# A two-stage attention network: the keys' norms from a split square, and what each engine does in which order

**Profile.** One profiled execution on the slowest core, in us unless ns is written; L12 is line 12 of the kernel. 1 busy time (PEld: TensorE's weight loads), 2 busy tenths in 40 slices (PEclk: granted clock), 3 DMA queues, 4 the chain that ended last, 5 costly groups with the idle time before them and its releaser, 6 DMA issues.

```text
span 4698.4 us, 120507 instructions
## 1 busy us (share of the span) xinstructions
PE 4510.0 (96%) x33712; PEld 3508.1 (75%) x33712; DVE 3649.2 (78%) x14136; ACT 3483.3 (74%) x11475; POOL 3714.6 (79%) x5602
## 2 busy tenths in 40 slices
PE   8999799999999999999999999999999999999997
PEld 5666577777777777777777777777777777777775
DVE  5666578888878888778887878888778888888885
ACT  4555477777777777777778777777777777777875
POOL 4444488888888888888888888888888888888885
PEclk9999899999999999999999999999999999999998
DMA  1000000000000000000000000000000000000000
GB/s 72 0 0 0 1 15 2 2 2 2 9 17 2 2 2 2 10 18 2 2 2 2 10 17 2 2 2 2 9 18 2 2 2 2 11 2 2 2 2 19
DMA packets 8896, 31.39 MB, mean 7 GB/s; under 512 B 704, under 2 KB 5568, under 8 KB 7232
## 3 DMA queue, kind: packets, MB, share of 16 engines
q1 hardware_dynamic: 8256, 23.92, 1.4%
HBM read 21.82 MB, written 2.10 MB: 5 GB/s over the span
## 4 chain that ended last, share of the span: by engine, by line
PE 64%; POOL 19%; issue 11%; DVE 4%; ACT 2%; POOLq 0%; DMA 0%; DVEq 0%; SPq 0%; ACTq 0%
POOL pp L1197 6%; PE TN L685 6%; POOL qkr L1224 6%; PE TN L554 6%; PE SS L586 4%; PE OO L662 4%; PE QY L570 4%; PE TN L687 3%; PE QY L634 3%; PE FF L647 3%; POOL qks L1213 3%; DVE qkx L855 3%; PE SS L589 3%; PE QY L571 3%; PE QY L572 2%
## 5 line engine op out<-in xcount | busy, mean ns | idle before, releaser
L1137 ACT ACTIVATE pp<-pp,nb 128x128 f32<-128x128 f32 (+1 forms) x3072 | 1234.6, 403 | 462.2 <-DVE nb L942 462.2
L1213 POOL TENSOR_TENSOR qks<-qkx,sinw 128x512 f32<-128x512 f32 x768 | 981.9, 1278 | 578.4 <-DVE qkx L855 565.5
L1224 POOL TENSOR_TENSOR qkr<-qkc,qks 128x512 f32<-128x512 f32 x768 | 985.9, 1284 | 3.9
L942 DVE CUSTOM_DVE_ANT_0 pp<-SS,cst,rq 128x128 f32<-128x128 f32 (+1 forms) x3072 | 940.5, 363 | 6.4 <-issue 3.8
L1197 POOL TENSOR_SCALAR pp<-pp,rec 128x160 f32<-128x160 f32 (+1 forms) x2304 | 867.0, 394 | 0.0
L854 DVE TENSOR_TENSOR qkc<-QY,cosw 128x512 f32<-128x512 f32 x768 | 530.1, 690 | 177.7 <-PE QY L572 165.2
L1072 ACT ACTIVATE pt<-TN 128x512 f32<-128x512 f32 x768 | 453.5, 590 | 227.1 <-PE TN L554 221.2
L1077 ACT ACTIVATE sq<-QY 128x512 f32<-128x512 f32 x768 | 457.3, 595 | 184.0 <-DVE qkx L855 183.6
L1137 ACT ACTIVATION_READ_ACCUMULATOR pp<-pp,nb 128x1 f32 x3072 | 574.7, 187 | 0.0
L855 DVE STREAM_SHUFFLE qkx<-QY 128x512 f32<-128x512 f32 x768 | 563.3, 733 | 0.0
L685 PE MATMUL TN<-sq,cst 128*128 128x256 f32 x1536 | 531.8, 428 | 5.8 <-ACT sq L1077 4.0
(11 more groups left out here) (154 smaller groups left out, 10623.2 us busy)
## 6 DMA issues: line engine op xcount, KB each, us to landing
wa<-in_attn_w SPq DMA_DIRECT2D x6, 1538.0 KB, 7.0
wf<-in_ffn_w SPq DMA_DIRECT2D x6, 512.0 KB, 3.6
wf<-in_ffn_w SPq DMA_DIRECT2D x6, 388.0 KB, 4.1
stream<-in_x SPq DMA_DIRECT2D x4, 512.0 KB, 12.3
out_y<-skip SPq DMA_DIRECT2D x4, 512.0 KB, 3.6
toep<-in_toeplitz SPq DMA_DIRECT2D x1, 1536.0 KB, 10.7
cst<-in_consts SPq DMA_DIRECT2D x1, 1296.5 KB, 7.5
wf<-in_ffn_w SPq DMA_DIRECT2D x6, 192.5 KB, 3.6
```

The lines of the kernel that those rows point to most:

```text
L942: last = v.tensor_tensor_reduce(pp[:, par, i, lo:hi], SS[:, i, lo:hi], cst[:, C_LOCAL + lo:C_LOCAL + hi], rq[:, par, k:k + 1], BIG, ALU.ad ...
L1137: last = a(pp[:, par, i, lo:hi], pp[:, par, i, lo:hi], ACT.Exp, bias=nb[:, par, k:k + 1], scale=-1.0, accum_out=psum[:, par, k:k + 1])
L1213: g.tensor_tensor(qks[:, p % 2, :], qkx[:, p % 2, :], sinw[:, :], ALU.mult).then_inc(qks_ready, 1)
L1224: g.tensor_tensor(qkr[:, par, :], qkc[:, par, :], qks[:, par, :], ALU.add).then_inc(qkr_ready, 1)
```

**Old kernel.**

| what | value |
|---|---|
| median of 3 runs | 4707.3 us (4704.55 to 4711.03) |
| the profiled execution | 4700.23 us, span 4698.4 us |
| TensorE, matmul | 4510.0 us busy (96%) |
| VectorE / ScalarE / GpSimd | 3649.2 (78%) / 3483.3 (74%) / 3714.6 us (79%) |
| chain that ended last | TensorE 64%, GpSimd 19%, issue 11%, VectorE 4%, ScalarE 2% |
| one step, from the start of its first QK product to the next one's | 3205.51 to 3210.85 us |
| VectorE in the step after that one | QK's last product starts at 3211.52; qkc starts at 3211.84, first minimum at 3213.53, the copy behind the last minimum at 3214.67 us |
| turning P's corner on VectorE (L835), per step | 238 ns |
| ScalarE's square of q and k (L1077, 128 x 512) | 595 ns, 768 times |

**Reference program.**

```python
def l2norm(t):
    return t / jnp.maximum(jnp.linalg.norm(t, axis=-1, keepdims=True), 1e-12)

def attn_layer(x, Wqkv, qs, ksc, Wo):
    qkv = x @ Wqkv
    q, k, v = (sh(q), sh(k), sh(v))            # [b, heads, n, 64]
    q = l2norm(q) * qs
    k = l2norm(k) * ksc
    q = q * cos * scale + rotate_half(q) * sin * scale
    k = k * cos * inv + rotate_half(k) * sin * inv
    out = local_attention(q, k, v)             # softmax over the window of 32 and the one before
    return out.transpose(0, 2, 1, 3).reshape(b, n, INNER) @ Wo

for i in range(DEPTH):                         # DEPTH = 6
    x = attn_layer(shift_tokens(x), Wqkv[i], q_scale[i], k_scale[i], Wo[i]) + x
    x = ffn_layer(shift_tokens(x), ...) + x
```

**Patch.** The keys' squares are split: ScalarE writes an fp32r square of the keys (sqh), the queries' square (sq), and then the keys' square in fp32 over the keys themselves in PSUM; VectorE subtracts the first from the third (sqr, fp32r). TensorE sums sqh and sqr in two fp32r products by an fp32r block matrix, where it took one fp32 product. QK is now released by that subtraction. The norms of a step are formed behind the scores of the next step and not at the step's own end (but for one step in sixteen); on ScalarE their logarithm and exponential follow the squares. On VectorE the rotation (qkc, qkx) goes ahead of the turning of P's corner, and the keys (unit) go behind the minima and the copy of the values. Some smaller pieces move as well (the second feed-forward product, the square of the deviations).

```diff
@@ -93,6 +93,7 @@
         causalb = sb("causalb", [P, S0W], BF16)
         mean_w = sb("mean_w", [P, P])
         eps = sb("eps", [P, 1])
+        blkr = sb("blkr", [P, P], F32R)
 
         dev = sb("dev", [P, T])
         dsq = sb("dsq", [P, T])
@@ -131,7 +132,9 @@
         xr = sb("xr", [P, 2, T], F32R)
         cosw = sb("cosw", [P, 2 * T])
         sinw = sb("sinw", [P, 2 * T])
-        sq = sb("sq", [P, 2 * T])
+        sq = sb("sq", [P, 2, T])
+        sqh = sb("sqh", [P, 2, T], F32R)
+        sqr = sb("sqr", [P, 2, T], F32R)
         qkc = sb("qkc", [P, 2, 2 * T])
         qkx = sb("qkx", [P, 2, 2 * T])
...
@@ -563,7 +568,7 @@
                         pe.wait_ge(low_ready, l * NCH + p + 1 + FIRST)
                     if p == 0:
                         pe.wait_ge(xr_ready, 2 * n + 2 + FIRST)
-                    pe.wait_ge(sq_ready, G + FIRST)
+                    pe.wait_ge(sqr_ready, G + FIRST)
                     for i in range(2):
                         c = w + i * P
                         o = qk[:, i * T:(i + 1) * T]
@@ -592,6 +597,10 @@
 
                 if behind:
                     turned(G, p, k0, k1)
+                if present(p, 1, k0, k1) and not (k0 and odd and k2 and p == 3):
+                    if role == "second" and p == 7:
+                        pe.wait_ge(b1_ready, l + 1 + FIRST)
+                    norms(G - 1, p - 1)
                 if k1 and p == 5:
                     pe.wait_ge(xs2_ready, n + FIRST)
                     if k2:
@@ -635,18 +644,8 @@
                                   start=(c == 0), stop=(c == NCH - 1))
                     if p == 4:
                         last.then_inc(y_done, 1)
-                if k3 and p == 5:
-                    if role is None or role == "last":
-                        pe.wait_ge(w2_in, l * 16 + 16)
-                    pe.wait_ge(fh_ready, n - 2 + FIRST)
-                    pe.wait_ge(xnew_ready, n - 3 + FIRST)
-                    if k2:
-                        pe.wait_ge(fval_ready, (n - 1) * FC + FIRST)
-                        pe.wait_ge(fgate_ready, (n - 1) * FC + FIRST)
-                    for j in range(FC):
-                        last = mm(FF[:, T:2 * T], wf[:, F_2 + j * P:F_2 + (j + 1) * P], fval[:, 1 - odd, j, :],
-                                  start=(j == 0), stop=(j == FC - 1))
-                    last.then_inc(w2_done, 1)
+                if k3 and p == 5 and not odd:
+                    second(l, n, k2, role, odd)
                 if present(p, 4, k0, k1):
                     par, c = p % 2, (p - 4) % NCH
                     pe.wait_ge(pt_ready, G - 3 + FIRST)
@@ -666,6 +665,8 @@
                                   start=False, stop=True, skip_group_check=True)
                     last.then_inc(pv_done, 1)
 
+                if k3 and p == 5 and odd:
+                    second(l, n, k2, role, odd)
                 if k2 and p == 0:
                     up(n - 2, 0)
                 if role == "second" and p == 6:
@@ -676,19 +677,37 @@
                         last = mm(NV[:, B1_AT + c:B1_AT + c + 1], wf[:, F_1 + c * P:F_1 + (c + 1) * P],
                                   wf[:, F_B:F_B + 1], start=True, stop=True)
                     last.then_inc(b1_done, 1)
-                if k0:
-                    pe.wait_ge(sq_ready, G + 1 + FIRST)
-                    pe.wait_ge(kr_ready, G + FIRST)
-                    pe.wait_ge(rq_ready, G + FIRST)
-                    if role == "second" and p == 7:
-                        pe.wait_ge(b1_ready, l + 1 + FIRST)
-                    mm(NV[:, 0:T], blk, sq[:, T:2 * T], start=True, stop=True)
-                    for t in range(TQ):
-                        last = mm(NV[:, T + 2 * t:T + 2 * t + 2], sq[:, t * P:(t + 1) * P], cst[:, C_BLK:C_BLK + P:HD],
-                                  start=True, stop=True)
-                    last.then_inc(n_done, 1)
+                if k0 and odd and k2 and p == 2:
+                    norms(G, p)
                 if role == "second" and p == 7:
                     pe.wait_ge(w1r_ready, l + 1 + FIRST)
+
+            def norms(g, p):
+
+                    par = p % 2
+                    pe.wait_ge(sqr_ready, g + 1 + FIRST)
+                    pe.wait_ge(kr_ready, g + FIRST)
+                    pe.wait_ge(rq_ready, g + FIRST)
+                    mm(NV[:, 0:T], blkr[:, :], sqh[:, par, :], start=True, stop=False)
+                    mm(NV[:, 0:T], blkr[:, :], sqr[:, par, :], start=False, stop=True)
+                    for t in range(TQ):
+                        last = mm(NV[:, T + 2 * t:T + 2 * t + 2], sq[:, par, t * P:(t + 1) * P],
+                                  cst[:, C_BLK:C_BLK + P:HD], start=True, stop=True)
+                    last.then_inc(n_done, 1)
+
+            def second(l, n, k2, role, odd):
+
+                if role is None or role == "last":
+                    pe.wait_ge(w2_in, l * 16 + 16)
+                pe.wait_ge(fh_ready, n - 2 + FIRST)
+                pe.wait_ge(xnew_ready, n - 3 + FIRST)
+                if k2:
+                    pe.wait_ge(fval_ready, (n - 1) * FC + FIRST)
+                    pe.wait_ge(fgate_ready, (n - 1) * FC + FIRST)
+                for j in range(FC):
+                    last = mm(FF[:, T:2 * T], wf[:, F_2 + j * P:F_2 + (j + 1) * P], fval[:, 1 - odd, j, :],
+                              start=(j == 0), stop=(j == FC - 1))
+                last.then_inc(w2_done, 1)
 
             def up(m, j):
 
...
@@ -728,6 +747,7 @@
             v.tensor_copy(identb[:, :], ident).then_inc(casts_ready, 1)
             v.tensor_copy(causalb[:, :], cst[:, C_CAUSAL:C_CAUSAL + S0W]).then_inc(casts_ready, 1)
             v.tensor_copy(identr[:, :], ident).then_inc(casts_ready, 1)
+            v.tensor_copy(blkr[:, :], blk)
             dve.wait_ge(hope_in, 32)
 
             v.tensor_scalar(hbias[:, 0:4], hv[:, V_BQ:V_BQ + 4], HD0 ** -0.5, cst[:, C_ONE:C_ONE + 1],
@@ -827,12 +847,6 @@
                     dve.wait_ge(tables_ready, l + 1 + FIRST)
                 if k1 and p == 5 and not (odd and k2):
                     shifted(n, at)
-                if present(p, 4, k0, k1):
-
-                    dve.wait_ge(sc_ready, G - 3 + FIRST)
-                    if present(p, 6, k0, k1):
-                        dve.wait_ge(pv_done, G - 5 + FIRST)
-                    v.transpose(pt[P - WIN:P, p % 2, :, 0, P:KB], pp[0:WIN, p % 2, :, P:KB]).then_inc(ptp_ready, 1)
                 if k2 and 1 <= p <= 3:
                     value(n - 2, p - 1, odd, k3)
                 if k3 and p == 6:
@@ -853,17 +867,23 @@
                     qk = QK
                     v.tensor_tensor(qkc[:, p % 2, :], qk[:, :], cosw[:, :], ALU.mult).then_inc(qkc_ready, 1)
                     v.stream_shuffle(qkx[:, p % 2, :], qk[:, :], SWAP).then_inc(qkx_ready, 1)
+                if present(p, 4, k0, k1):
+
+                    dve.wait_ge(sc_ready, G - 3 + FIRST)
+                    if present(p, 6, k0, k1):
+                        dve.wait_ge(pv_done, G - 5 + FIRST)
+                    v.transpose(pt[P - WIN:P, p % 2, :, 0, P:KB], pp[0:WIN, p % 2, :, P:KB]).then_inc(ptp_ready, 1)
                 late = odd and k2 and p == 4
                 if not late:
                     sums(G, p, k0, k1)
-                    unit(G, p, k0, k1)
-                masked(G, p, k0, k1)
-                if late:
-                    unit(G, p, k0, k1)
                 if role == "second" and p == 7:
                     dve.wait_ge(b1_done, l + 1 + FIRST)
                     v.tensor_tensor(b1g[:, :], NV[:, B1_AT:B1_AT + 2 * FC], wf[:, F_B1:F_B1 + 2 * FC], ALU.add)\
                         .then_inc(b1_ready, 1)
+                masked(G, p, k0, k1)
+                if k0:
+                    dve.wait_ge(sq_ready, G + 1 + FIRST)
+                    v.tensor_tensor(sqr[:, p % 2, :], QK[:, T:2 * T], sqh[:, p % 2, :], ALU.subtract).then_inc(sqr_ready, 1)
                 if k1 and p == 7:
                     dve.wait_ge(frstd_ready, n + FIRST)
                     v.tensor_tensor(xn[:, :], FF[:, 0:T], rstd[:, :], ALU.mult).then_inc(fxn_ready, 1)
@@ -885,16 +905,17 @@
                     dve.wait_ge(w1r_ready, l + FIRST)
                     v.tensor_scalar(w1g[:, :], wf[:, F_1:F_G], wf[:, F_G:F_G + 1], None, ALU.mult)\
                         .then_inc(w1g_ready, 1)
+                unit(G, p, k0, k1)
                 if present(p, 4, k0, k1):
                     c = (p - 4) % NCH
                     dve.wait_ge(pv_done, G - 3 + FIRST)
                     if c == 0 and k1:
                         dve.wait_ge(y_done, n - 1 + FIRST)
                     v.tensor_copy(aot[:, odd if p >= 4 else 1 - odd, c, :], OO[:, 0:T]).then_inc(aot_ready, 1)
+                if late:
+                    sums(G, p, k0, k1)
                 if late and k1:
                     shifted(n, at)
-                if late:
-                    sums(G, p, k0, k1)
 
             def shifted(n, at):
...
@@ -1054,17 +1075,15 @@
 
```

(54 more changed lines are left out.)

**Forecast.** TensorE was taken to set the pace, busy 776.5 of 800 us in the second stage. Saving 0.25 us a step, 190 us over 768 steps, less a fifth, gave 150 us less: 4,555 us, range 4,495 to 4,650.

**Outcome.** Change in run time: -1.8%.

The changed kernel takes 4621.75 us, median of 4 runs (4616.21 to 4624.01), beside 4705.93 us for the kernel before: a ratio of 0.982 (95% interval 0.9803 to 0.9837), 84 us less. The profiled execution took 4621.68 us.

What follows compares the result with a forecast made beforehand.

Steps and rivals of the forecast that it cites:

- the term that the sum was built on: TensorE's queue, keys' product: two fp32r passes at 0.24 to 0.33 us replace fp32's 0.53, saving 190 us over 768 steps.
- The saving on TensorE: Keys' product in TensorE's queue: 0.20 to 0.29, say 0.25 us a step saved, 190 us over 768 steps.
- What it adds lies on engines with room: Second stage: VectorE's added 0.40 us and ScalarE's 0.49 fit a 5.09 us step, with engines all near 90% busy.
- a loop of some 4.1 us through QK's single buffer: From QK's first product through qkc, P's corner, minima and subtraction: some 4.1 us, claimed to fit the step.
- The allowance of a fifth: A fifth of the gain given back, chiefly in steps with value copies, table loads and feed-forward work.
- The strongest case against: VectorE keeps 0.7 of about 1.03 us idle: step 5.40 us, kernel about 4,755 us; slower by over 0.2% given 0.06.

**Why the prediction was right in time and mostly wrong in its reason.**

The prediction was 4,555 us (4,495 to 4,650), faster. It fell out at 4621.75 us: faster, inside the range, with 84 us of the 150 forecast. The reason was another, so that the time came out inside the range is in good part luck: the term that the sum was built on netted about 11 us, and the one that made the gain stood in it at nothing.

**The main cause of the gain is the new order, not the shorter product.** The new order with the old fp32 product and no split takes 4632.5 us, 71 us less than before (ratio 0.9852). The split on top of it moves 4632 to 4622 us; the intervals of the ratios, 0.9852 (0.9836 to 0.9869) and 0.982 (0.9803 to 0.9837), touch, so a net gain of the split is not clear of noise. In the old order the split makes the kernel 76 us slower, 4779.6 us.

**What the order mends above all is one wait of TensorE in each sequence.** In step 5 (of 0 to 7) the second feed-forward product waited for GpSimd's product of gate and values, and started 0.05 to 0.10 us after that had ended. From the start of the centring product ahead of it, which needs 0.51 us, it took 0.95 (even) and 1.33 us (odd sequences). Norms moved into that place, and in odd sequences P times the values, fill the gap, worth 60 us in all by these distances and 45 us by the idle time in the trace. Moving only the second product later in the old kernel gave 35 us, as other waits grew; moving it ahead of the norms and of the centring product in the new order cost 155 us: in the profiled executions its idle time rose by 95 us, and its busy time by 66 us at a lower granted clock (0.972 against 0.986). The prediction counted the moves as nothing: it priced the split and took the order only as its setting. The wait stood in the trace of before, 40.0 + 10.8 us on that product. How the rest of the 71 us divides between the norms' new place, VectorE's order and the smaller moves was not separated.

**The saving on TensorE was mis-sized a little.** Forecast at 0.25 us a step, or 190 us; two fp32r passes measured 0.34 us against 0.53, which is 0.19 us, or 146 us, just under the forecast's lower bound of 0.20. The first pass costs 0.22 us, as one behind another kind of product does, and the second 0.12.

**"What it adds lies on engines with room" is the step that failed.** The subtraction took 0.42 us, as priced at 0.40, but it did not vanish: with it taken out the kernel took 4553.6 us, so it costs about 68 us. With the subtraction kept and the fp32 product put back in place of the two passes the kernel took 4677.2 us, so the passes are worth 55 us there. The forecast compared means: 4.70 us of VectorE's work, and a loop of some 4.1 us through QK's single buffer, with a step of 5.09 us. The steps are not alike: before, steps 6 and 7 of a sequence took 4.2 to 4.7 us, as TensorE has less to do there. In step 6 of an even sequence TensorE now needs 4.0 us, but the release of q and k through rotation, minima and subtraction takes 4.4 us, and VectorE runs without a gap. There the shorter product brings nothing (4.44 us with the fp32 product, 4.45 with the passes) and the subtraction adds 0.26 us and more; with it taken out, the step takes 4.00 us.

**The allowance of a fifth, some 40 us, for new waits was too small.** TensorE's busy time fell by 143.5 us and its idle time rose by 65 us, although the moves had ended some 45 us of waits (40.0 + 10.8 ahead of the second product before, 5.3 after); 79 us of the new idle time is the wait for the subtraction. The mean granted clock fell as well, from 0.986 to 0.980. By an estimate from these clocks and the spans of 4698.4 and 4619.9 us that is worth at most some 27 us, and the sum had no term for it.

**The strongest case against did not come, but it was the right place to look.** It had VectorE keep 0.7 of its 1.03 us of idle time a step, for 4,755 us. Something like it came in the old order: the split alone took 4779.6 us, with 180 us of TensorE waiting for the subtraction ahead of the norms. In the new order, where the norms are formed a step later, TensorE's wait for the subtraction is 79 us, all at the start of a step.

**What to carry to other kernels.**

Price a change of order and a change of arithmetic apart, and run each alone: here the order was worth 71 us by itself, and the arithmetic gave about 11 us with it and lost 76 us without it. Before placing work on "an engine with room", compare it with the shortest step, not the mean: here the loop through the single buffer set the pace in step 6, at 4.4 us, while the mean step took 5.2. A wait that the profile calls "issue" in the bounding engine may be another engine's late product; find who finishes just before it ends, and put independent work ahead of it.

**What had not been expected of the hardware.**

A wait of TensorE was followed by a stretch at a lower clock. In each layer's second sequence a small product for the feed-forward bias now waits for VectorE, since the keys come later there: 1.45 us in the layer shown, 8.1 us over the six layers. Busy time and granted clock (the third number from the right) in that step and the next two, after the change:

```profile
3309.17:3316.35 7.18, 5.51 (x49) 4.56 (x47) 5.49 (x22) 6.67 (x25) 6.38 (x10) 1.00 0.00 1
3316.35:3323.30 6.95, 6.90 (x38) 4.90 (x37) 4.85 (x19) 4.36 (x16) 5.76 (x9) 0.60 0.00 0
3323.30:3328.89 5.59, 5.59 (x44) 4.68 (x42) 4.44 (x18) 3.40 (x12) 3.35 (x6) 0.89 0.01 3
```

And the first two of these steps before:

```profile
3361.59:3367.40 5.81, 5.56 (x49) 4.63 (x48) 4.34 (x19) 4.55 (x16) 5.79 (x8) 1.00 0.00 1
3367.40:3372.35 4.95, 4.53 (x37) 3.46 (x37) 3.92 (x18) 3.43 (x11) 3.67 (x6) 1.00 0.01 2
```

In this layer the clock was 1.00 before. Now it is full in the step with the wait and 0.60 on the mean in the next one, part of it at 1.2 in place of 2.4 GHz, and it is so in the layers 1 to 5 (counted from 0). On the mean over these five layers the two steps took 5.83 and 5.66 us before and take 7.18 and 6.94 now, a loss that the sum had no term for. It comes with the order and not with the split: with the moves alone the two steps take 6.99 and 7.22 us. That the wait alone lowers the clock is not shown, for before, without that wait, the second step had a clock of 0.72 and 0.55 in two of the five layers. The kernel with the widest gaps ahead of the second product also had the lowest mean clock, 0.972 against 0.986, and lost more than the gaps.
